# x's first half rounded by ScalarE ahead of the second's normalisation; the value weights loaded through ScalarE's queue and rounded last

## The edit

The tile of x's second half that ScalarE normalised (tile 6) goes to VectorE, so ScalarE goes on to round the first half; the value weights' two loads move from SyncE's queue to ScalarE's; ScalarE rounds both after the first projections' high parts, no longer before them; GpSimd lowers them in the order in which they are rounded; VectorE makes the masks after the first low parts, no longer before them; and TensorE runs one 512-column filler matmul before the router's logits. TensorE's list is the same.

```diff
--- before.py
+++ after.py
@@ -35,9 +35,9 @@
 
 
 PE_ORDER = """ka.0 kb.0 q.0 lg s3.0 v13 v12 v7 v6 v0 s2.0 v1 v14 v11 s1.0 v9 v10 rk s0.0
...
-ACT_ORDER = """rw3 hka.0 hkb.0 hq.0 eg ve13 ve12 x31.0 ve7 ve0 ve6 x30.0 ve1 ve14 ve11 x21.0 ve9 x20.0 ve10 x10.0 x11.0 ve15
...
-DVE_ORDER = """mk lka.0 lkb.0 lq.0 gl sh m31.0 af m30.0 ch m21.0 m20.0
...
-POOL_ORDER = """ow lv3 lv2 rw4 lv4 rw5 lv5 z31.0 z30.0 z20.0 z21.0 z11.0
...
+ACT_ORDER = """hka.0 hkb.0 hq.0 rw2 rw3 eg ve13 ve12 x31.0 ve7 ve0 ve6 x30.0 ve1 ve14 ve11 x21.0 ve9 x20.0 ve10 x10.0 x11.0
...
+DVE_ORDER = """lka.0 lkb.0 lq.0 mk gl sh m31.0 af m30.0 ch m21.0 m20.0
...
+POOL_ORDER = """ow lv2 lv3 rw4 lv4 rw5 lv5 z31.0 z30.0 z20.0 z21.0 z11.0
...
 
 
 def build(nc, x, other_bias, wq, wk, wv, wm, w12, b2, wr, br, out, xs, ys):
@@ -206,7 +206,7 @@
         RING = len(ring)
 
         FIRST, LATER = slice(0, P), slice(P, HD)
-        DVE_TILES, ACT_TILES, POOL_TILES = (0, 1, 4, 5), (2, 6), (3, 7)
+        DVE_TILES, ACT_TILES, POOL_TILES = (0, 1, 4, 5, 6), (2,), (3, 7)
         V_EARLY, V_LATE = slice(0, HD // 2), slice(HD // 2, HD)
         x_in = [sem(f"x_in{c}") for c in range(2)]
         other_in = sem("other_in")
@@ -435,7 +435,7 @@
             load_weights(sp, 1)
             sp.wait_ge(wr_zero, 2)
             sp.dma_start(wr_raw[:, 0:E], wr).then_inc(wr_in, DMA)
-            for n in range(2, len(WEIGHT_PARTS)):
+            for n in range(4, len(WEIGHT_PARTS)):
                 load_weights(sp, n)
 
             for start in (V_EARLY.start, V_LATE.start):
@@ -843,6 +843,7 @@
                 if kind == "o":
                     project_out(pair)
                 if kind == "lg":
+                    keep_busy(1, BANK)
                     route()
                 if kind == "rk":
                     rank()
@@ -866,15 +867,17 @@
             act.wait_ge(wr_zero, 2)
             act.dma_start(br_rows[:, 0:E], br.rearrange("(a e) -> a e", a=1).to_broadcast([P, E])).then_inc(br_in, DMA)
             act.dma_start(other[:, :], other_bias).then_inc(other_in, DMA)
+            for n in range(2, 4):
+                load_weights(act, n)
 
             def deviations(c):
                 cols = slice(c * SLOTS, (c + 1) * SLOTS)
                 act.wait_ge(var_ready, c + 1)
                 nc.scalar.activation(std[:, cols], moments[:, cols, 1], ACT.Sqrt, bias=eps[:, 0:1]).then_inc(std_ready, 1)
 
-            def normalise(c):
-                act.wait_ge(shift_made, c + 1)
-                for n in of_half(ACT_TILES, c):
+            def normalise():
+                act.wait_ge(shift_made, 1)
+                for n in ACT_TILES:
                     nc.scalar.activation(xn[:, n, :], x_sb[:, n, :], ACT.Identity, scale=rstd[:, n:n + 1],
                                          bias=shift[:, n:n + 1]).then_inc(normed[n // SLOTS], 1)
 
@@ -954,15 +957,13 @@
             act.wait_ge(eps_made, 1)
             deviations(0)
             round_weights(0)
-            normalise(0)
+            normalise()
             deviations(1)
             round_weights(1)
             act.wait_ge(wr_in, DMA)
             nc.scalar.activation(wr_high[:, :], wr_raw[:, :], ACT.Copy).then_inc(wr_rounded, 1)
-            normalise(1)
             high_x(0)
             high_x(1)
-            round_weights(2)
             table = ACT.Sqrt
             for kind, n, pair in ACT_PROGRAM:
                 needed = {"x": ACT.Exp, "eg": ACT.Exp, "g": ACT.Gelu}.get(kind, table)
```

More of the change, by code:

```diff
@@ L37 @@
 PE_ORDER = """ka.0 kb.0 q.0 lg s3.0 v13 v12 v7 v6 v0 s2.0 v1 v14 v11 s1.0 v9 v10 rk s0.0 ka.1 ov v15 kb.1 v4 v5 v8 v2 t5.0 v3 t0.0 t1.0 t3.0 q.1 t2.0 a0.0 t4.0 t8.0 s3.1 t7.0 t6.0 gt a2.0 a1.0 s2.1 a3.0 a6.0 a5.0 a7.0 s1.1 a4.0 a8.0 s0.1 kb.2 xt0 q.2 ka.2 t5.1 t0.1 t3.1 t1.1 t2.1 t4.1 up0 t8.1 s3.2 a0.1 a4.1 a1.1 a2.1 a5.1 s2.2 t7.1 t6.1 dn0 s0.2 s1.2 o.0 q.3 kb.3 xt1 xt2 ka.3 t2.2 t0.2 up1 t4.2 t5.2 a3.1 a6.1 a7.1 a8.1 t8.2 t3.2 t1.2 s3.3 xt3 up2 dn1 up3 t7.2 s2.3 t6.2 dn2 o.1 s0.3 s1.3 a0.2 a4.2 a3.2 a2.2 a1.2 a6.2 a5.2 a7.2 a8.2 xt4 kb.4 q.4 t5.3 t0.3 t1.3 ka.4 t8.3 t4.3 up4 t3.3 t2.3 s3.4 a0.3 a4.3 t6.3 dn3 s2.4 t7.3 xt5 o.2 dn4 s1.4 s0.4 a5.3 a1.3 a6.3 a2.3 a3.3 a7.3 a8.3 xt6 ka.5 t0.4 t1.4 xt7 q.5 t3.4 t2.4 t5.4 kb.5 t8.4 t4.4 up5 s3.5 up6 up7 dn5 s2.5 t6.4 t7.4 xt8 a0.4 a6.4 a1.4 a2.4 a3.4 a4.4 s0.5 s1.5 xt9 xt10 dn6 up8 ka.6 kb.6 a5.4 a7.4 a8.4 t0.5 o.3 t4.5 t2.5 q.6 xt11 t5.5 dn7 t1.5 dn8 t8.5 up9 t3.5 up10 s3.6 up11 t6.5 dn9 dn10 s2.6 t7.5 dn11 o.4 a0.5 a2.5 s0.6 s1.6 a1.5 a4.5 a3.5 a6.5 a5.5 ka.7 kb.7 t3.6 t0.6 q.7 t4.6 t5.6 a7.5 a8.5 t8.6 t1.6 t2.6 s3.7 a0.6 a3.6 a1.6 s2.7 o.5 a5.6 t6.6 t7.6 s0.7 s1.7 a6.6 a4.6 a2.6 a7.6 a8.6 t0.7 t5.7 t2.7 t3.7 t1.7 o.6 t4.7 a0.7 a1.7 a4.7 a2.7 a3.7 a5.7 t6.7 t7.7 t8.7 a6.7 a7.7 a8.7 tc o.7"""
-ACT_ORDER = """rw3 hka.0 hkb.0 hq.0 eg ve13 ve12 x31.0 ve7 ve0 ve6 x30.0 ve1 ve14 ve11 x21.0 ve9 x20.0 ve10 x10.0 x11.0 ve15 hkb.1 ve4 ve5 x1.0 ve8 ve2 e5.0 ve3 x0.0 e0.0 hka.1 hq.1 wr e4.0 x31.1 x30.1 e7.0 x21.1 ge x20.1 x11.1 c.0 x10.1 hq.2 hkb.2 e0.1 hka.2 e1.1 e2.1 e4.1 x0.1 x1.1 g0 x30.2 x31.2 x20.2 x21.2 e7.1 x1.2 x0.2 x11.2 hq.3 xe2 hka.3 hkb.3 x10.2 g1 e8.2 c.1 g2 ye1 g3 x31.3 x30.3 x21.3 x20.3 x10.3 x1.3 x11.3 c.2 x0.3 hkb.4 hq.4 e5.3 e0.3 hka.4 e8.3 e4.3 g4 x31.4 e7.3 x30.4 x20.4 x21.4 x10.4 x11.4 ye4 x0.4 hka.5 x1.4 xe7 hq.5 e2.4 c.3 hkb.5 e8.4 g5 g6 g7 x31.5 x30.5 x21.5 x20.5 xe8 xe9 x10.5 x0.5 x1.5 x11.5 g8 e0.5 hka.6 e4.5 c.4 xe11 hkb.6 ye7 hq.6 ye8 g9 e3.5 g10 g11 x30.6 x31.6 ye11 x20.6 x21.6 x1.6 x11.6 e7.5 x10.6 hka.7 e3.6 x0.6 hkb.7 hq.7 e4.6 e5.6 c.5 x30.7 x31.7 e2.6 x20.7 x21.7 e6.6 e7.6 x11.7 x0.7 x10.7 c.6 e5.7 e2.7 e3.7 e1.7 e4.7 x1.7 e6.7 e7.7 e8.7 c.7"""
@@ L39 @@
-DVE_ORDER = """mk lka.0 lkb.0 lq.0 gl sh m31.0 af m30.0 ch m21.0 m20.0 ci i3.0 m11.0 m10.0 of i2.0 og pl m1.0 i1.0 pm m0.0 lkb.1 i0.0 e1.0 e3.0 lq.1 lka.1 e8.0 e2.0 m31.1 m30.1 e6.0 i3.1 m21.1 m20.1 m10.1 i2.1 m11.1 m0.1 m1.1 w.0 xe0 i1.1 e5.1 e3.1 lq.2 lkb.2 lka.2 i0.1 e8.1 m30.2 m31.2 m20.2 m21.2 i3.2 e6.1 i2.2 m0.2 m1.2 m11.2 m10.2 ye0 i0.2 d.0 xe1 e2.2 e0.2 i1.2 e4.2 lq.3 lkb.3 e5.2 lka.3 e3.2 e1.2 m30.3 xe3 m31.3 w.1 e7.2 m20.3 m21.3 m0.3 e6.2 i3.3 m10.3 i2.3 m1.3 m11.3 ye2 d.1 i1.3 w.2 xe4 lkb.4 lq.4 e1.3 i0.3 lka.4 e3.3 e2.3 m31.4 m30.4 ye3 e6.3 m21.4 m20.4 d.2 i3.4 m11.4 i2.4 m0.4 xe5 m10.4 m1.4 xe6 e0.4 i1.4 e1.4 lka.5 e3.4 e5.4 lq.5 lkb.5 e4.4 i0.4 w.3 m31.5 m30.5 ye5 e6.4 m21.5 m20.5 e7.4 i3.5 i2.5 m10.5 m1.5 m0.5 m11.5 i0.5 i1.5 ye6 xe10 d.3 e2.5 lka.6 e5.5 w.4 e1.5 lq.6 e8.5 lkb.6 m30.6 m31.6 e6.5 ye9 ye10 m20.6 i3.6 m21.6 i2.6 m1.6 m11.6 m0.6 m10.6 i1.6 d.4 e0.6 i0.6 lq.7 lkb.7 lka.7 w.5 e1.6 m30.7 m31.7 e8.6 i3.7 m20.7 m21.7 i2.7 m0.7 m11.7 d.5 m10.7 i1.7 e0.7 w.6 m1.7 i0.7 d.6 cm w.7 ac d.7"""
@@ L40 @@
-POOL_ORDER = """ow lv3 lv2 rw4 lv4 rw5 lv5 z31.0 z30.0 z20.0 z21.0 z11.0 z10.0 st0 st1 z0.0 z1.0 st2 wl st3 rs st4 z30.1 z31.1 st5 z21.1 z20.1 st6 st7 z10.1 z11.1 st8 st9 z0.1 z1.1 st10 st11 z30.2 z31.2 z21.2 z20.2 z11.2 z10.2 z1.2 z0.2 z31.3 z30.3 z20.3 z21.3 z10.3 z11.3 gd0 z1.3 z0.3 gd1 gd2 z30.4 z31.4 z20.4 z21.4 gd3 gd4 z10.4 z11.4 gd5 z1.4 gd6 z0.4 z30.5 gd7 z31.5 z21.5 z20.5 gd8 z10.5 z11.5 gd9 z0.5 z1.5 gd10 z31.6 z30.6 z21.6 gb0 z20.6 gb1 gb2 z10.6 z11.6 gb3 gb4 gb5 z1.6 z0.6 gb6 gb7 z30.7 gb8 z31.7 z20.7 z21.7 gb9 z11.7 z10.7 gb10 gb11 z0.7 z1.7"""
+ACT_ORDER = """hka.0 hkb.0 hq.0 rw2 rw3 eg ve13 ve12 x31.0 ve7 ve0 ve6 x30.0 ve1 ve14 ve11 x21.0 ve9 x20.0 ve10 x10.0 x11.0 ve15 hkb.1 ve4 ve5 x1.0 ve8 ve2 e5.0 ve3 x0.0 e0.0 hka.1 hq.1 wr e4.0 x31.1 x30.1 e7.0 x21.1 ge x20.1 x11.1 c.0 x10.1 hq.2 hkb.2 e0.1 hka.2 e1.1 e2.1 e4.1 x0.1 x1.1 g0 x30.2 x31.2 x20.2 x21.2 e7.1 x1.2 x0.2 x11.2 hq.3 xe2 hka.3 hkb.3 x10.2 g1 e8.2 c.1 g2 ye1 g3 x31.3 x30.3 x21.3 x20.3 x10.3 x1.3 x11.3 c.2 x0.3 hkb.4 hq.4 e5.3 e0.3 hka.4 e8.3 e4.3 g4 x31.4 e7.3 x30.4 x20.4 x21.4 x10.4 x11.4 ye4 x0.4 hka.5 x1.4 xe7 hq.5 e2.4 c.3 hkb.5 e8.4 g5 g6 g7 x31.5 x30.5 x21.5 x20.5 xe8 xe9 x10.5 x0.5 x1.5 x11.5 g8 e0.5 hka.6 e4.5 c.4 xe11 hkb.6 ye7 hq.6 ye8 g9 e3.5 g10 g11 x30.6 x31.6 ye11 x20.6 x21.6 x1.6 x11.6 e7.5 x10.6 hka.7 e3.6 x0.6 hkb.7 hq.7 e4.6 e5.6 c.5 x30.7 x31.7 e2.6 x20.7 x21.7 e6.6 e7.6 x11.7 x0.7 x10.7 c.6 e5.7 e2.7 e3.7 e1.7 e4.7 x1.7 e6.7 e7.7 e8.7 c.7"""
@@ new lines @@
```

(2 more changed lines are left out.)

## The program it belongs to

```python
def reference(x, query_mat, key_mat, value_mat, linear_m1, ws1, bs1, ws2, bs2, We1, Be1, We2, Be2, Wr, br):
    xn = _layernorm(x)                                  # x: (4, 1024, 128)
    # attention, 16 heads of 64, causal
    q, k, v = (einsum('btc,chd->bhtd', xn, m) for m in (query_mat, key_mat, value_mat))
    w = softmax(where(causal, einsum('bhtd,bhzd->bhtz', q, k) * 64 ** 0.5, -inf))
    o = einsum('bhtz,bhzd->bhtd', w, v).transpose(0, 2, 1, 3).reshape(4, 1024, 1024)
    attn = o @ linear_m1
    # shared expert, and the best 3 of 31 routed experts
    shared = gelu(xn @ ws1 + bs1) @ ws2 + bs2
    gates = top_3(softmax(xn @ Wr + br))
    routed = sum(gates[..., e] * (gelu(xn @ We1[e] + Be1[e]) @ We2[e] + Be2[e]) for e in range(31))
    return x + attn + (shared + routed + xn)
```

## The kernel as it stood

| what | before |
|---|---|
| median time of three runs | 191.8 us |
| profiled execution, its time | 192.26 us |
| its span on the slowest core (core 4) | 190.5 us |
| spans of the 8 cores | 187.1 to 190.5 us |
| TensorE busy | 179.3 us, 94% |
| ScalarE busy | 139.2 us, 73% |
| VectorE busy | 135.8 us, 71% |
| GpSimd busy | 115.6 us, 61% |
| HBM traffic | 97 GB/s over the span |

### One profiled run, no edit

One profiled execution on the slowest core, in us unless ns is written; L12 is line 12 of the kernel. 1 busy time (PEld: TensorE's weight loads), 2 busy tenths in 40 slices (PEclk: granted clock), 3 DMA queues, 4 the chain that ended last, 5 costly groups with the idle time before them and its releaser, 6 DMA issues.

```text
span 190.5 us, 4143 instructions; the slowest of 8 cores (187.1 to 190.5 us)
## 1 busy us (share of the span) xinstructions
PE 179.3 (94%) x1481; PEld 138.8 (73%) x1481; DVE 135.8 (71%) x348; ACT 139.2 (73%) x305; POOL 115.6 (61%) x167
## 2 busy tenths in 40 slices
PE   6896899999989999999999999999999999988983
PEld 2574677876777778797897889878898767666761
DVE  3746999997757787786868769774494955765474
ACT  3555778976769988479897778898967978187640
POOL 8649608589988593302960786509960288889820
PEclk9997999999999999999999999999999999999999
DMA  5642999950001055122440513161222311110101
GB/s 142 135 169 67 382 178 286 214 186 28 14 28 45 28 165 158 67 75 94 120 160 0 151 59 97 31 191 29 83 64 105 107 36 43 45 28 15 31 14 55
DMA packets 9172, 18.69 MB, mean 98 GB/s; under 512 B 1728, under 2 KB 3680, under 8 KB 8896
## 3 DMA queue, kind: packets, MB, share of 16 engines
q1 hardware_dynamic: 7136, 14.93, 26.6%
q0 software_dynamic: 1296, 3.02, 5.5%
q10 hardware_dynamic: 720, 0.48, 0.8%
HBM read 11.87 MB, written 6.55 MB: 97 GB/s over the span
## 4 chain that ended last, share of the span: by engine, by line
PE 56%; POOL 22%; DVE 6%; issue 6%; DMA 5%; ACT 2%; SPq 1%; POOLq 0%; DVEq 0%; ACTq 0%
PE scores L683 13%; PE ring L694 12%; POOL probs L531 9%; PE o_ps L721 8%; POOL w_ring L562 6%; PE ring L790 6%; PE ring L803 5%; DMA w_raw<-wv 5%; POOL xs L546 3%; PE ring L777 3%; POOL probs L525 3%; DVE probs L1058 3%; PE scores L648 1%; PE scores L649 1%; PE scores L653 1%
## 5 line engine op out<-in xcount | busy, mean ns | idle before, releaser
L531 POOL TENSOR_SCALAR probs<-probs,row_inv 128x1024 f32<-128x1024 f32 (+3 forms) x64 | 49.1, 772 | 42.4 <-DVE row_inv L1063 40.6
L920 ACT ACTIVATE probs<-probs,neg_max 128x512 f32<-128x512 f32 (+3 forms) x64 | 52.4, 821 | 13.0 <-DVE neg_max L1058 13.0
L1058 DVE CUSTOM_DVE_ANT_0 probs<-scores,mask 128x256 f32<-128x256 f32 (+3 forms) x64 | 50.6, 820 | 15.0 <-PE scores L683 14.9
L694 PE MATMUL ring<-ident,probs 128*128 128x128 f32 x288 | 38.8, 276 | 1.6 <-POOL probs L531 1.3
L683 PE MATMUL scores<-k_parts,q_parts 64*128 64x512 f32 (+1 forms) x288 | 35.6, 377 | 3.6 <-DVE neg_max L1058 1.8
L694 PEld LDWEIGHTS ring<-ident,probs 128*128 128x128 f32 x288 | 32.0, 141 | 7.5 <-POOL probs L531 3.1
L721 PE MATMUL o_ps<-turned,v_all 128*64 128x256 f32 (+2 forms) x448 | 35.6, 308 | 0.0
L683 PEld LDWEIGHTS scores<-k_parts,q_parts 64*128 64x128 f32 x288 | 23.6, 187 | 12.2 <-DVE neg_max L1058 4.7
L721 PEld LDWEIGHTS o_ps<-turned,v_all 128*64 128x64 f32 x448 | 24.2, 137 | 11.2 <-issue 4.3
L1067 DVE COPY turned<-ring 128x512 f32<-128x512 f32 x37 | 24.9, 686 | 8.4 <-PE ring L694 7.9
L892 ACT ACTIVATE turned<-ring 128x512 f32<-128x512 f32 x35 | 19.7, 595 | 9.1 <-PE ring L694 9.0
(11 more groups left out here) (151 smaller groups left out, 272.9 us busy)
## 6 DMA issues: line engine op xcount, KB each, us to landing
w_ring<-w SPq DMA_DIRECT2D x7, 514.0 KB, 7.4
tokens<-xs SPq DMA_DIRECT2D x10, 256.0 KB, 3.5
xs<-w_ring SPq DMA_DIRECT2D x2, 1024.0 KB, 11.4
ys<-xn SPq DMA_DIRECT2D x7, 256.0 KB, 2.5
ys<-third_result SPq DMA_DIRECT2D x3, 256.0 KB, 4.2
xs<-w_ring SPq DMA_DIRECT2D x1, 640.0 KB, 14.7
w_raw<-wv SPq DMA_DIRECT2D x2, 256.0 KB, 9.8
w_raw<-wm SPq DMA_DIRECT2D x1, 512.0 KB, 5.9
```

Of the source, the lines that this page charges most:

```text
L531: nc.gpsimd.tensor_scalar(at, at, inv, 1.0, ALU.mult, ALU.mult).then_inc(scaled, 1)
L694: last = nc.tensor.transpose(bank(*key)[:, b * P:(b + 1) * P], tile, ident[:, :])
L920: nc.scalar.activation(at, at, ACT.Exp, bias=neg_max[:, pair % 2, i:i + 1], scale=-1.0, accum_out=row_sum[:, pair % 2, i:i + 1]).then_inc( ...
L1058: nc.vector.tensor_tensor_reduce(probs_of(s, h), score_bank(s, h), masks[s % 2][:, T - width:T], -1.0, -2 * NEG, ALU.add, ALU.min, neg_max ...
```

## Measured

Slower: a run takes 1.6% more time than it did.

The change made the kernel slower: 195.22 us (median of 4 runs, 194.79 to 195.51) against 192.01 us for the kernel before, measured beside it. The ratio is 1.0165, with a 95% interval of 1.0137 to 1.0192. The spans of the eight cores in the profiled execution are now 191.6 to 193.8 us (mean 192.7), where they were 187.1 to 190.5 us (mean 188.6). Of the four executions of the changed kernel this one has the highest mean; the other three have 191.0 to 191.6 us.

What follows compares the result with a forecast made beforehand. It took a DMA, the value weights' load, to bound the first 16 us. Gains of 1.5 and 1.2 us less a 0.3 us hole made 2.4 us, less 0.2 us left 2.2 us: 189.6 us, range 188.5 to 191.3 us.

Steps and rivals of the forecast that it cites:

- The term of 1.5 us: First scores on TensorE: without the value weights' load and rounding in their path, they start at 14.4 instead of 15.95 us.
- the logits' matmuls would set the scores' start: TensorE's front: the logits' matmuls, first in its list, run to about 14.4 us, and the scores start there.
- The clock's term: First score matmuls on TensorE: with no hole before them the clock holds, 1.31 instead of 2.47 us, saving 1.2 us.
- the 0.3 us of the sum: First value matmul: value weights lowered in the other order hold it until about 16.0 us, a hole of 0.3 us.
- the opposite case: ScalarE's queue: value weights land after 17 us, holding exponentials and values, with a second clock fall, 193.0 us; slower 0.08.

## Looking back

### Why the prediction was wrong

The prediction was that the value weights' load stood in front of the first scores, that taking it away would start them 1.5 us earlier and keep TensorE's clock, for 189.6 us. The kernel took 195.2 us instead, 3.2 us more than before.

- **The main cause, which the sum left out: the masks' new place on VectorE.** The change makes the masks after the first low parts. There they run beside GpSimd's subtraction of the value weights and its rounding of the next ones. Before, on core 2, `key_at` (the key positions that the masks are made of) and the two masks took 0.28 and 1.30 us ahead of the subtractions, and the first row maximum waited for scores, not for VectorE; after, they took 1.32 and 2.23 us on the path from the first scores to their row maximum. With the masks alone put back ahead of the low parts the changed kernel took 191.3 us, 0.998 of the kernel before; with only the masks moved, the kernel before took 195.9 us, 1.021 of it. The prediction's sum has no term for the move, and so took these three instructions at nothing.
- **The mechanism is contention with GpSimd, and not the place in the list by itself.** With GpSimd told to wait for the masks, and VectorE's list as in the change, `key_at` and the masks took 0.28 and 0.62 us and the kernel 190.95 us, 0.9946 of the kernel before. By the Trainium skill, page "SBUF — State Buffer", section "Who interferes with whom", VectorE in a two-port mode and GpSimd share a pair of ports, and whoever issues first holds it for the whole instruction. The trace agrees: `key_at` began 0.04 us after a GpSimd subtraction and ended just behind it. The same happened behind the masks: the subtraction of the row's peak from the router's logits (L1126, the shift) took 1.31 us after, where it took 0.59 us on core 2 before. Not every VectorE instruction was held. The row maximum, whose scores come from PSUM, took 1.21 to 1.23 us whatever GpSimd did, and the two reductions around it took 0.28 and 0.29 us with a subtraction beside them.
- **The term of 1.5 us was read from a core that is not typical.** On the slowest core before, the scores did wait for the weights, 6.3 us after the first projection. On six of eight cores the weights had been rounded before the projections ended, and the scores started 4.84 us after the first projection. After, they start 4.67 us after it on all. So the step is worth 0.17 us on six cores and 1.5 to 1.6 us on two, and since the time is that of the slowest core, it counts only as far as those two were the slowest. The next slowest core before, core 1, with 190.1 us against 190.5 us, did not have this wait. It was also said that the logits' matmuls would set the scores' start; that held (they end at about 15.7 us, the scores begin at 15.71 us, with the first projection at 11.04 us).
- **The clock's term was too large and its fall came elsewhere.** The prediction took 1.2 us for the scores' matmuls at full clock, 2.47 us against the 1.31 us of a later group. After, with the clock at 1.00, the first scores took 1.66 us, so the term is 0.8 us. It also tied the fall to a hole in front of the scores. In the kernel before, core 1 had TensorE busy 1.95 us of 14 to 16 us and still got 0.50 over 16 to 18 us, while cores 2, 3, 5 and 6 with the same 1.95 us kept 1.00. With the change the clock held through the first scores on all cores, as forecast, and then fell on six of them, in or behind the hole that VectorE's delay had made in TensorE's work from 18 to 26 us. The Trainium skill, page "TensorE: Matmul & The Clock Gate", says that the throttled state is the default and activity releases it. The trace agrees in part: the fall came behind 0.43 us of work in 2 us on core 4 before, but core 2 after, with the same hole as core 1, kept 1.00, so the hole alone doesn't decide it. What does is left open.
- **What held.** A delay at the front does reach the end. In the mean of the eight cores the second row maximum came 20.4 us after the span's start before and 23.3 us after, 2.9 us later (0.3 us of it because the first projection itself started later); the other 1.2 us of the mean span's 4.1 us came behind it, on the six cores whose clock fell. The first value matmul waited 0.07 us behind the scores, not the 0.3 us of the sum. The moved loads cost nothing: back on SyncE's queue the kernel took 195.2 us as well. So the opposite case that the prediction gave (the weights landing late in ScalarE's queue, then a second clock fall, 193.0 us) had the direction and the second fall, but not the cause. The change without the masks' move gives 0.2% (0.9978, 0.9956 to 1.0001), not the 1.1% that was forecast.

### What to carry to other kernels

Before a short VectorE instruction is moved, look at what GpSimd runs at the new place. Elementwise instructions that take 0.3 us alone and both read and write SBUF (the masks, the shift of the logits, the scaling `aff`) ended here, where a GpSimd instruction had started before them, only with that instruction, and a chain of them waited once for each; a reduction, or an instruction that takes its scores from PSUM, was not held. Where a wait of the slowest core is to be taken away, read the same milestone on every core first; what holds one core of eight may hold no other. A semaphore that keeps the two engines apart can be worth more than the overlap that it gives up: here it cost the first value matmul 1.1 us and gave back 4.3 us.

### What was not expected of the hardware

The clock's fall in the front differs between cores that run the same list at nearly the same times. In the kernel before it fell to 0.50 over at least part of 14 to 20 us on cores 0, 1, 4 and 7, whose spans are 189.2 to 190.5 us, and not on cores 2, 3, 5 and 6, whose spans are 187.1 to 187.8 us. Where two of them can be compared, the clock by itself is the smaller part of that difference. Cores 1 and 2 start their first projection within 0.05 us of each other; at half clock the first scores take 2.70 us instead of 1.66 us, so the first row maximum comes 1.0 us later on core 1. That puts the router's scaling (`aff`) beside GpSimd's next subtraction, where it takes 2.23 us instead of 0.29 us, and the second row maximum and the end come 2.9 us later.

x's first half was ready for the statistics at anything from 4.0 to 5.8 us, by core and by run, with the kernel before and with all the variants, by 4.9 us on average with the value loads on SyncE's queue and by 5.0 us with them on ScalarE's. This spread of over 1 us is not the change's.
